# A first layer's opening and a gate's weights reordered: angles first, squares and masks on GpSimd, table loads by name

## The diff under test

- Loads: v's bias moves from the early tile to the late one; the first weights are loaded in two pieces; the experts' second bias (b2) is loaded after the second half of the experts' weights and not before the second layer's stores.
- Warm-up: the idle tile is cleared in two pieces, and TensorE's short matmuls wait for the first alone.
- Opening: the angles are finished on VectorE ahead of the first biased half; their sine is ahead of the first square on ScalarE; a one-column exponential stands where the table is to change; the logarithm of the second half is a function of its own, still behind the first squares; both halves of the first masks are made in one place; the coefficients come later.
- GpSimd squares the low half and makes the first round's masks (`spins`, `gains`), which VectorE did.
- Norms of v are taken at step 0, not 2, sums at steps 2 and 7, signs at 3 and 8 (before: 5, 6 and 6, 7); the scaling of v on GpSimd precedes its copies of the top head.
- The last copies of the twelve steps, and the waits ahead of the scores, are in another order.
- Gate: the two best are picked from the logits; their weights are (1 ± tanh(d/2))/2 with d the second logit less the first; ScalarE does a one-column Gelu first and the tangent behind the first expert's Gelus.

```diff
 EARLY, N_EARLY = columns(("bias_qk", QH), ("phase", 1), ("gates", DEPTH * QH * 4), ("weights", CIRCUITS),
-                         ("logits", CIRCUITS), ("xmask", COLS_X), ("quarter", 1), ("sign", 1), ("phase_out", 1), ("bias_v", E))
+                         ("logits", CIRCUITS), ("xmask", COLS_X), ("quarter", 1), ("sign", 1), ("phase_out", 1))
 LATE, N_LATE = columns(("bias_out", E), ("bias_v2", E), ("bias_o", E), ("ln1_w", 1), ("ln1_b", 1), ("bias_q2", 1),
                        ("bias_k2", 1), ("ln2_w", 1), ("ln2_b", 1), ("b1", N_EXP * FF_BLK), ("order", N_EXP),
-                       ("w_gate", N_EXP), ("fold", P))
+                       ("w_gate", N_EXP), ("fold", P), ("bias_v", E))
...
         SWAPPED_HEADS = (slice(4, 7, 2), slice(3, 8, 2), slice(0, 3, 2), slice(1, 2))
         STATES_OF_LAST = (2, 2, 4, 4)
-        V_NORMS, V_SUMS = 2, 5
+        V_NORMS, V_SUMS, V_SIGNS = 0, (2, 7), (3, 8)
...
         def _(sp):
             sp.dma_start(xT[:], a["xT"]).then_inc(d_xT, 16)
-            sp.dma_start(wqkvT[:], a["wqkvT"]).then_inc(d_wqkv, 16)
+            sp.dma_start(wqkvT[:, 0:2 * E], a["wqkvT"][:, 0:2 * E]).then_inc(d_wqkv, 16)
             sp.dma_start(bones[:], a["bones"]).then_inc(d_bones, 16)
+            sp.dma_start(wqkvT[:, 2 * E:], a["wqkvT"][:, 2 * E:]).then_inc(d_bones, 16)
             sp.dma_start(masks[:], a["masks"]).then_inc(d_masks, 16)
...
                                  v_scratch[q].rearrange("j (a y) d -> a j (y d)", y=ROWS_Y)).then_inc(s_v[k], 16)
-
-            sp.wait_ge(s_blocks_pool, N_CHUNK)
-            sp.wait_ge(s_top_block, NT)
-            sp.wait_ge(s_state, STEPS)
-            sp.wait_ge(s_top_last, 2)
-            sp.dma_start(b2[:], a["b2"].unsqueeze(0).to_broadcast([P, N_EXP, E])).then_inc(d_b2, 16)
...
             experts(1)
+            sp.wait_ge(s_blocks_pool, N_CHUNK)
+            sp.wait_ge(s_top_block, NT)
+            sp.wait_ge(s_state, STEPS)
+            sp.wait_ge(s_top_last, 2)
+            sp.dma_start(b2[:], a["b2"].unsqueeze(0).to_broadcast([P, N_EXP, E])).then_inc(d_b2, 16)
...
             nc.gpsimd.memset(Qblk[:], 0.0).then_inc(s_clear_q, 1)
+            pool.wait_ge(s_trig, 1)
+            pool.wait_ge(s_supin, 1)
+            pool.wait_ge(d_masks, 16)
+            spins(nc.gpsimd, 1)
+            pool.wait_ge(s_raw, 2)
+            nc.gpsimd.tensor_tensor(sq0[:, 0:4, :], raw[:, 0:4, :], raw[:, 0:4, :], ALU.mult).then_inc(s_sq_low, 1)
+            pool.wait_ge(s_gains, 1)
+            gains(nc.gpsimd, 1)
             pool.wait_ge(s_vb, 1)
             pool.wait_ge(s_r, 2)
             nc.gpsimd.tensor_tensor(vsq[:], vb[:], vb[:], ALU.mult).then_inc(s_vsq, 1)
-            pool.wait_ge(s_gained, 1)
             spins(nc.gpsimd, 2)
             gains(nc.gpsimd, 2)
+
+            pool.wait_ge(s_vinv, 1)
+            vh = vb[:].rearrange("p t (h d) -> p (t h) d", d=QD)
+            nc.gpsimd.tensor_tensor(vh, vh, vn[:].unsqueeze(2).to_broadcast([P, NT * QH, QD]), ALU.mult).then_inc(s_vn, 1)
+            pool.wait_ge(s_vn, 1)
+
             def other(r):
...
                 pool.wait_ge(s_top_last, half + 1)
-
-            pool.wait_ge(s_vinv, 1)
-            vh = vb[:].rearrange("p t (h d) -> p (t h) d", d=QD)
-            nc.gpsimd.tensor_tensor(vh, vh, vn[:].unsqueeze(2).to_broadcast([P, NT * QH, QD]), ALU.mult).then_inc(s_vn, 1)
             pool.wait_ge(s_clear_q, 1)
...
                 nc.tensor.matmul(ps[0:BLK, 7, 0:1], idle[:, 0:BLK], idle[:, 0:1], start=True, stop=True)
+            pe.wait_ge(s_warm, 2)
             warm(WARM[0], 7)
...
                     mm.then_inc(s_proj, 1)
-            pe.wait_ge(d_bones, 16)
-            for k, half in enumerate((1, 0)):
+            def sums_of_squares(k, half):
+
                 pe.wait_ge(s_sq_low if k else s_sq, 1)
                 nc.tensor.matmul(ps[:, SUM_BANKS[half], :], bones[:], sq0[:, 4 * half:4 * (half + 1), :], start=True,
                                  stop=True).then_inc(s_ss, 1)
+
+            pe.wait_ge(d_bones, 2 * 16)
+            sums_of_squares(0, 1)
             for q in range(NT):
...
             mm.then_inc(s_v_ps, 1)
-
+            sums_of_squares(1, 0)
...
                 swapped(c)
+            pe.wait_ge(s_top_block, NT)
+            pe.wait_ge(s_blocks_pool, N_CHUNK)
+            pe.wait_ge(s_blocks, N_CHUNK)
             pe.wait_ge(s_swapped, N_CHUNK)
-            pe.wait_ge(s_blocks, N_CHUNK)
             pe.wait_ge(s_blocks_dve, N_CHUNK)
-            pe.wait_ge(s_blocks_pool, N_CHUNK)
-            pe.wait_ge(s_top_block, NT)
...
             act.wait_ge(s_eps, 3)
             nc.scalar.activation(first_sin[:], eps[:], ACT.Sin)
+            act.wait_ge(s_ang, 1)
+            nc.scalar.activation(trig[:], ang[:], ACT.Sin).then_inc(s_trig, 1)
             act.wait_ge(s_raw, 1)
             nc.scalar.activation(sq0[:, 4:8, :], raw[:, 4:8, :], ACT.Square).then_inc(s_sq, 1)
-            act.wait_ge(s_ang, 1)
-            nc.scalar.activation(trig[:], ang[:], ACT.Sin).then_inc(s_trig, 1)
+            nc.scalar.activation(first_exp[:], eps[:], ACT.Exp)
             act.wait_ge(s_supin, 1)
             nc.scalar.activation(sup[:], sup[:], ACT.Exp).then_inc(s_supexp, 1)
-            def inverse_norms(k, half):
+            def logarithms(k, half):
                 act.wait_ge(s_ssmax, k + 1)
                 i = slice(4 * half, 4 * (half + 1))
                 nc.scalar.activation(inv[:, i, :], inv[:, i, :], ACT.Ln).then_inc(s_act, 1)
+
+            def inverse_norms(k, half):
+                i = slice(4 * half, 4 * (half + 1))
                 act.wait_ge(s_act, k + 1)
                 nc.scalar.activation(inv[:, i, :], inv[:, i, :], ACT.Exp, scale=-0.5).then_inc(s_inv, 1)
...
                     act.wait_ge(s_ss, 1)
                 nc.scalar.activation(sq0[:, CHUNKS[k], :], raw[:, CHUNKS[k], :], ACT.Square).then_inc(s_ctrl0, 1)
+            logarithms(0, 1)
             inverse_norms(0, 1)
             first_squares(0)
+            logarithms(1, 0)
             inverse_norms(1, 0)
...
                 squared(N_CHUNK + c - 1)
+                if c == 1:
+                    act.wait_ge(s_vss, 1)
+                    nc.scalar.activation(vn[:], vn[:], ACT.Ln).then_inc(s_act, 1)
+                    act.wait_ge(s_act, 3)
+                    nc.scalar.activation(vn[:], vn[:], ACT.Exp, scale=-0.5).then_inc(s_vinv, 1)
             for step in range(N_CHUNK, STEPS):
...
                     squared(step + N_CHUNK - 1)
-                if step == N_CHUNK:
-                    act.wait_ge(s_vss, 1)
-                    nc.scalar.activation(vn[:], vn[:], ACT.Ln).then_inc(s_act, 1)
-                    act.wait_ge(s_act, 3)
-                    nc.scalar.activation(vn[:], vn[:], ACT.Exp, scale=-0.5).then_inc(s_vinv, 1)
                 if step >= STEPS - N_CHUNK + 1:
...
             swapped_copy(2)
+            blocks(N_CHUNK - 1)
             swapped_copy(3)
-            blocks(N_CHUNK - 1)
...
                                      bias=l("ln2_b")).then_inc(s_hT, 1)
-            act.wait_ge(s_gmax, 1)
-            nc.scalar.activation(prob[:], prob[:], ACT.Exp).then_inc(s_gexp, 1)
+            nc.scalar.activation(first_gelu[:], eps[:], ACT.Gelu_apprx_tanh)
             for x in range(N_EXP):
...
                                          bias=late[:, n:n + 1]).then_inc(s_gelu, 1)
+                if x == 0:
+                    act.wait_ge(s_gmax, 1)
+                    nc.scalar.activation(best[:], best[:], ACT.Tanh, scale=0.5).then_inc(s_gexp, 1)
             nc.scalar.activation(first_sqrt[:], eps[:], ACT.Sqrt)
...
                 ins.then_inc(s_dve, 1)
                 dve.wait_ge(s_dve, done[0])
-            nc.vector.memset(idle[:], 0.0).then_inc(s_warm, 1)
+            nc.vector.memset(idle[:, 0:P], 0.0).then_inc(s_warm, 1)
+            nc.vector.memset(idle[:, P:], 0.0).then_inc(s_warm, 1)
             dve.wait_ge(d_early, 16)
             gates = e("gates").rearrange("p (n i w) -> p n i w", n=DEPTH, i=QH)
...
             then(nc.vector.tensor_scalar(turns[:], turns[:], MAGIC, None, ALU.subtract))
-            then(nc.vector.tensor_reduce(sup_sum[:, 0:1], e("logits"), AX, ALU.max))
-            nc.vector.tensor_scalar(sup[:], e("logits"), sup_sum[:, 0:1], None, ALU.subtract).then_inc(s_supin, 1)
-
             def biased(k, half):
...
                                         e("bias_qk")[:, i].unsqueeze(2).to_broadcast([P, 4, P]), ALU.add).then_inc(s_raw, 1)
-            biased(0, 1)
             for part in (TWO_PI_1, TWO_PI_2, TWO_PI_3):
...
             nc.vector.tensor_scalar(ang[:], ang[:], PI_BELOW, -PI_BELOW, ALU.min, ALU.max).then_inc(s_ang, 1)
+            biased(0, 1)
+            then(nc.vector.tensor_reduce(sup_sum[:, 0:1], e("logits"), AX, ALU.max))
+            nc.vector.tensor_scalar(sup[:], e("logits"), sup_sum[:, 0:1], None, ALU.subtract).then_inc(s_supin, 1)
             biased(1, 0)
-            dve.wait_ge(s_raw, 2)
```

(77 more changed lines are left out.)

## What the kernel has to compute

```python
def _entangle(state, gates):                 # three rounds over seven pairs of heads
    for depth in range(3):
        ctrl = abs(s1) ** 2
        rot = cos(theta / 2) * s2 + sin(theta / 2) * exp(1j * phi) * conj(s2)
        state = [ctrl * rot + (1 - ctrl) * s2, last head]
# q, k, v = x @ W_qkv.T + b_qkv, each head scaled to norm 1, times exp(1j * phases)
q_ent, k_ent = _entangle(q), _entangle(k)
coh = exp(1j * angle(sum(v, heads)))
# per circuit: |<q_ent, k_ent>|**2 over heads, softmax, sqrt, @ v * coh, clip; sum; @ W_out.T + b_out
x = layernorm(x + that)
# second layer: attention of 16 heads, then a mixture of 8 experts with the best two
probs = softmax(t @ w_gate); tw, ti = top_k(probs, 2); tw = tw / sum(tw)
out = sum over e of (sum of tw where ti == e) * (gelu(t @ w1[e] + b1[e]) @ w2[e] + b2[e])
```

## Where the time went without the edit

| | |
|---|---|
| time, median of 3 (lowest, highest) | 152.5 us (152.2, 156.34) |
| the profiled execution | 151.9 us |
| its span, page's core (cores 148.5 to 149.7) | 149.3 us |
| busy: PE, DVE, ACT, POOL | 122.2, 84.6, 83.3, 43.8 us |
| chain that ended last, by engine | PE 56%, ACT 17%, DVE 13%, issue 11% |
| granted clock, mean of the cores | 0.917 to 0.940 |

### Profiler output for the unedited kernel

One profiled execution on the slowest core, in us unless ns is written; L12 is line 12 of the kernel. 1 busy time (PEld: TensorE's weight loads), 2 busy tenths in 40 slices (PEclk: granted clock), 3 DMA queues, 4 the chain that ended last, 5 costly groups with the idle time before them and its releaser, 6 DMA issues.

```text
span 149.3 us, 4567 instructions; the slowest of 8 cores (148.5 to 149.7 us)
## 1 busy us (share of the span) xinstructions
PE 122.2 (82%) x1610; PEld 82.5 (55%) x1620; DVE 84.6 (57%) x224; ACT 83.3 (56%) x172; POOL 43.8 (29%) x76
## 2 busy tenths in 40 slices
PE   4986678886496479799998999998878999999970
PEld 5554564546455346464644344433344789999970
DVE  1469877983276871728775667771134574333363
ACT  3046787882434671253577969698603755555550
POOL 7200228673996019279023012222001000000000
PEclk9999999998555555999999999999999999999999
DMA  3960990144300002003249920000000000000001
GB/s 94 200 183 0 270 272 29 25 50 125 92 4 4 4 2 64 0 4 87 71 116 273 309 108 0 4 0 0 0 7 0 0 0 4 2 0 0 0 2 35
DMA packets 8703, 9.11 MB, mean 61 GB/s; under 512 B 4618, under 2 KB 7306, under 8 KB 8170
## 3 DMA queue, kind: packets, MB, share of 16 engines
q1 hardware_dynamic: 8538, 8.71, 21.3%
q10 hardware_dynamic: 144, 0.13, 0.4%
HBM read 7.85 MB, written 0.98 MB: 59 GB/s over the span
## 4 chain that ended last, share of the span: by engine, by line
PE 56%; ACT 17%; DVE 13%; issue 11%; DVEq 1%; ACTq 1%
PE ps L970 9%; PE ps L955 8%; PE ps L802 5%; PE ps L787 5%; PE ps L760 4%; PE ps L539 3%; PE ps L846 2%; ACT M L1034 2%; PE ps L572 2%; PE ps L709 2%; ACT ex L1079 2%; PE ps L670 2%; ACT probs L1177 2%; ACT M L1025 1%; PE ps L685 1%
## 5 line engine op out<-in xcount | busy, mean ns | idle before, releaser
L1496 DVE TENSOR_REDUCE neg_max<-ps 128x2 f32<-128x1024 f32 x16 | 19.2, 1222 | 7.2 <-PE ps L760 6.6
L1177 ACT ACTIVATE probs<-ps 128x512 f32<-128x512 f32 x32 | 18.4, 596 | 4.1 <-PE ps L787 3.1
L1205 ACT ACTIVATE Z<-ps,late_sb 128x256 f32<-128x256 f32 x32 | 13.1, 476 | 10.9 <-PE ps L955 10.7
L970 PEld LDWEIGHTS ps<-w_sb,Z 128*128 128x128 f32 x128 | 15.3, 192 | 1.2 <-issue 0.9
L970 PE MATMUL ps<-w_sb,Z 128*128 128x128 f32 x128 | 15.5, 275 | 0.5 <-ACT Z L1205 0.5
L955 PE MATMUL ps<-M,w_sb 128*128 128x256 f32 x64 | 15.1, 381 | 0.0
L539 PE MATMUL ps<-idle 128*128 128x512 bf16 x39 | 13.2, 464 | 1.9 <-issue 1.9
L1592 DVE SCALAR_TENSOR_TENSOR sq<-ps,weight,sq 128x128 f32<-128x128 f32 x16 | 5.5, 349 | 13.3 <-PE ps L970 13.3
L787 PE MATMUL ps<-Qs,states 128*128 128x256 bf16 x64 | 11.8, 274 | 1.0 <-ACT Qs L1165 0.3
L955 PEld LDWEIGHTS ps<-M,w_sb 128*128 128x128 f32 x64 | 11.6, 190 | 1.3
L802 PE MATMUL ps<-probs,Qblk 128*32 128x256 f32 x128 | 10.0, 389 | 0.0
(11 more groups left out here) (221 smaller groups left out, 240.6 us busy)
## 6 DMA issues: line engine op xcount, KB each, us to landing
w_sb<-w SPq DMA_DIRECT2D x4, 1024.0 KB, 9.4
states<-k_scratch SPq DMA_DIRECT2D x2, 288.0 KB
Z<-b SPq DMA_DIRECT2D x1, 512.0 KB, 5.1
k_scratch<-U SPq DMA_DIRECT2D x3, 128.0 KB
Qs<-q_scratch SPq DMA_DIRECT2D x2, 144.0 KB
late_sb<-late SPq DMA_DIRECT2D x1, 283.0 KB, 5.9
xT_sb<-xT SPq DMA_DIRECT2D x1, 256.0 KB, 3.5
x<-x_rows SPq DMA_DIRECT2D x1, 256.0 KB, 4.8
```

The costliest lines, as they stand in the source:

```text
L970: mm = nc.tensor.matmul(ps[:, down_banks(x)[q], 0:P], hidden[:, x % 2, f, q * P:(q + 1) * P], w2[:, x, f, :], start=f == 0, stop=f == FF_B ...
L1177: nc.scalar.activation(probs[:, g % 2, k, j:j + 2, :].rearrange("p j t -> p (j t)"), ps[:, TILE_BANKS[k % 2], :], ACT.Exp).then_inc(s_prob ...
L1205: nc.scalar.activation(hidden[:, x % 2, f, :], ps[:, bank, c:c + OWN], ACT.Gelu_apprx_tanh, bias=late[:, n:n + 1]).then_inc(s_gelu, 1)
L1496: nc.vector.tensor_reduce(neg_max[:, p % 2, j * NQ:(j + 1) * NQ], ps[:, 2 * (u % 2):2 * (u % 2) + 2, :], AX, ALU.max, negate=True).then_in ...
```

## On the chip

The kernel now needs 0.74% more time.

| | before | after |
|---|---|---|
| time, median (lowest, highest) | 152.47 us (152.2, 156.34) | 153.61 us (153.44, 153.83) |
| ratio, 95% interval | | 1.0074 [1.0044, 1.0103] |
| the profiled execution | 151.9 us | 153.44 us |
| span, page's core (all cores) | 149.3 us (148.5 to 149.7) | 151.6 us (151.0 to 151.6) |
| busy: PE, DVE, ACT, POOL | 122.2, 84.6, 83.3, 43.8 us | 129.3, 82.9, 83.9, 46.9 us |

The ratios leave out executions well above the others of their kernel, such as the one at 156.34 us, and those in which one die ran at a lower clock than the other.

The account below looks back on a forecast made before the run. Opening and rounds were taken as bound by a ScalarE, VectorE and TensorE chain, the experts by TensorE alone. Gains of 0.7 + 0.6 + 0.3 + 0.5 = 2.1 us gave 150.4 us, range 148.9 to 152.0 us.

Parts of the forecast that it names:

- so 0.5 us is gained, not 1.3: Gate: table load of 1.28 us goes ahead of the Gelus; TensorE stood for only 0.50 us, so 0.5 us gained.
- The opening: Low half's square moves to GpSimd, clamp about 0.6 us sooner, first logarithm near 11.1 rather than 11.81 us: 0.7 us gained.
- The angles: Opening: finishing the angles first costs nothing more, since their work is needed either way.
- The rounds: Clamp of v's norms (0.93 us) no longer holds back the product at 23.34 us; of about 0.9 us, 0.6 counted.
- The first sum of v: Rounds: it comes into the place of the clamp of v's norms and waits for GpSimd, which is now fuller.
- the last copies: End of the rounds: the last copy on ScalarE goes into a gap, an estimate of 0.3 us.
- The shorter chain of the gate's weights: Gate: it gains nothing, since VectorE waits for TensorE there.
- The strongest way to a slower end: GpSimd some 2 us late holds VectorE; tangent loads tables twice (2.6 us, half shows): about 155.8 us; slower by over 2%: 0.03.

## Review

### Why the forecast of a gain was wrong

**The main cause.** The changed gate loads the Gelu's table at the start of the experts' first matmuls and no longer in the midst of them (113.65 us, before 117.18). This took away a stop of 0.50 us on TensorE ahead of the first expert's second matmuls, and with unbroken work there the granted clock of the experts went from 1.00 to 0.81. On core 2, the experts took 33.2 us instead of 29.1. One wait that makes TensorE stand 0.72 us at the same place, all else as changed, gave 150.25 us instead of 153.61 us with a clock of 1.00. The two were timed on different occasions; by their ratios to the kernel before, 0.9881 and 1.0074, the wait is worth 1.9%, some 2.9 us. The gate's change alone made the kernel before 3.8 us slower (155.73 against 151.92 us), at 0.81; all the rest of the change without it made it 1.7 us faster (150.23 us), at 1.00. With a stop, put back in either way, all eight executions kept every core at or under 148.0 us; without it each of the changed kernel's six had at least four cores at 150.4 us and more.

**The step that failed** is "so 0.5 us is gained, not 1.3": the gate was priced as a stop removed at an unchanged clock. The stop did vanish, as forecast. But the experts' matmuls themselves, 29.3 - 0.72 = 28.6 us with the stop put back, took 33.2 us without it: 4.6 us for the 0.5 us that was saved. The forecast took it for granted that the experts' rate is theirs by right and that a change ahead of them only shifts them.

**The opening** was forecast to gain 0.7 us, since GpSimd takes a square out of VectorE's queue ahead of the clamp (the lower bound put on the sums of squares) that the first logarithm waits for. It gained 0.46 us (first logarithm at 11.35 instead of 11.81 us). The square no longer stands ahead of the clamp, as forecast, and the table load, forecast to end by about 11.0 us, ended at 10.51 us. But the clamp was to start about 0.6 us sooner than 11.03 us, and it started at 10.56, 0.47 us sooner: it then waited 1.08 us for TensorE's sum of squares, whose own input was ready only at 9.22 us. The angles were put first at no cost: the first biased half starts at 7.81 us, before at 7.84. The trace before already showed this sum ending at 10.50 us (9.40 + 1.10):

```profile
9.40 1.10 PE L560 MATMUL ps<-states,bones_sb 128*128 128x512 f32 x2 [0.84 <-ACT states L988]
```

**The rounds** were forecast to gain 0.6 us, since the clamp of v's norms leaves its place ahead of a product on VectorE. The product that it had held back starts 1.02 us sooner (22.32 instead of 23.34), 0.56 us more than the opening's 0.46. The clamp of v's norms is as long as before, 0.93 us, in its new form; it was moved to where the next product waits less, but not free of charge. The product now behind the clamp started only 0.12 us sooner (19.73 instead of 19.85); its factors were ready at 19.31 us, and the clamp ran until 19.70. The first sum of v, which was to wait for GpSimd, did not: it ran right behind a product, at 21.81 us.

**Both and the last copies** came to 1.40 us at the start of the first attention's scores on core 2 (33.49 instead of 34.89), 1.70 us in the mean of the eight cores, where 0.7 + 0.6 + 0.3 = 1.6 us had been added up. The 0.3 us for the last copies had no row behind it; between that product and the scores core 2 gained 1.40 - 1.02 = 0.38 us, of which the copies' own part is not shown. All the rest of the change without the gate measured 1.7 us as a whole, so the sum of these terms was well sized. That the changed kernel with the added wait took 150.25 us, near the 150.4 us forecast, is in part luck: the kernel before stood at 151.92 us beside it and not at the 152.5 us forecast from, and the forecast counted 0.5 us for a stop that this kernel has.

**The shorter chain of the gate's weights** on VectorE was said to gain nothing, and no gain shows: with the gate put back 150.23 us (stop of 0.50 us), with the changed gate and a stop of 0.72 us 150.25 us.

**The strongest way to a slower end** was put down to GpSimd's lateness and two table loads. Neither came: GpSimd ended the low square at 11.33 us, ahead of the second clamp at 13.41 us, which needs its sum, and the tangent behind the Gelus loaded nothing. The way that did come, the clock, was not among those thought of, although the profile before already showed TensorE at 1.00 and without a pause from 121 to 145 us, which made the clock there the thing with the most to lose.

**How the level could have been read beforehand.** The Trainium skill, page "TensorE: Matmul & The Clock Gate", under "Seeing it yourself", tells of a peak-current limiter that takes TensorE to 13/16 of its clock, 0.81, when three or more cores of a die run dense matmuls, and that operands of all zeros do not trip it. The level agrees with the trace (0.81 on eight cores). The run with zeros (1.00) goes the same way, though only the hidden tile was zero there and the first matmuls multiplied real values. A reader of that page would have had a rival with its level beside it, an estimate of 25 / 0.81 = 31 us for the 25 us of unbroken experts, near 6 us more; 4.6 us was measured. But the kernel before ran the same matmuls on all cores at 1.00 in the profiled execution, so the load alone does not decide; with a stop of 0.5 us at its start the clock was kept.

Left open: why so short a stop keeps the clock, whether one elsewhere or a shorter one would do, and what sets the clock to 0.81. Only the stop ahead of the second matmuls was tried, at 0.50 and 0.72 us. Nor is it shown that a stop always keeps the clock: one of seven executions of the kernel before, which has the stop, took 161.41 us with one die at mean clocks of 0.809 to 0.831, and no trace of it was kept. And the parts do not add up to the whole: 3.8 - 1.7 = 2.1 us, where the whole change cost 1.1 us.

### What to carry to other kernels

Before a short stop of TensorE is taken out ahead of a long dense stretch on all cores, read the granted clock of that stretch, and price the case that it falls as well: here 0.5 us of waiting held 4 us. Time a change of several parts by part, since a gain of 1.7 us and a loss of 3.8 us, each measured alone, stood behind a difference of 0.7%. And after any change compare the clock by stretch before the order of the instructions: the same rows, 21% longer (4.24 against 3.51 us for a pair), are not a matter of waits.

### What the runs showed of the hardware

- **A granted clock between TensorE's two levels.** Beside 1.00 (2.4 GHz) and 0.50 (1.2 GHz, for instance from 49 to 61 us before and from 45 to 58 us after) the experts ran at 0.81. The clock fell there from 1.00 within 2 us and stayed to the end of the matmuls.
- **It need not take a whole die.** In one timed execution of the changed kernel cores 0, 1, 4 and 5 had spans of 151.1 to 151.7 us with mean clocks of 0.881 to 0.904, and cores 2, 3, 6 and 7 145.9 to 147.1 us with 0.918 to 0.952: the same program on the cores with the higher clock is 4 to 6 us shorter. The metric takes the slowest core, so it hardly differs (153.58 us). Four cores of a die go together by the page "TensorE: Matmul & The Clock Gate" of the Trainium skill, under "Seeing it yourself"; these means show two of each die, and the measurement decides. Of the other five executions, three had the lower clocks on one die alone, one on all eight cores and one on six of them.
- **It depends on the data.** With zeros as the hidden tile, and the same instructions, the clock stayed at 1.00 and the kernel took 148.83 us.
- **A small instruction of VectorE ends with one of GpSimd.** The clamp of 128x32 elements took 0.93 us in both kernels, in two forms, and each time it ended 0.04 us after a masking product of GpSimd: 22.49 + 0.93 = 23.42 beside 22.44 + 0.94 = 23.38 us before, 18.77 + 0.93 = 19.70 beside 18.71 + 0.95 = 19.66 us after. In the kernel with zeros it started later within the product (19.14 beside 19.04 us), took 0.90 us and again ended 0.05 us after it. That GpSimd holds the clamp is read from these times; no run had the clamp without the product. Before and after:

```profile
22.44 0.94 POOL L345 TENSOR_TENSOR sq<-masks_sb,gain_of 128x448 f32<-128x448 f32 x1
...
18.71 0.95 POOL L348 TENSOR_TENSOR sq<-masks_sb,gain_of 128x448 f32<-128x448 f32 x1
```

The Trainium skill, page "GPSIMD Engine Reference", section "1. Specifications", says that GpSimd shares its interfaces to the on-chip memory with VectorE and contends with instructions in a two-port mode or with two inputs there. The trace fits this for the clamp; the reduction of 128x512 just before it, also beside GpSimd's work, took 0.67 us, no more than VectorE's other instructions of that size (0.69 us).

- **The tangent shares the table of the Gelu by tanh.** No load stands between the two (0.20 us for the tangent). A load took 1.28 us each time, as in the Trainium skill's page "ScalarE: Activation LUTs", section "What `ACT_TABLE_LOAD` costs"; the further 1.38 us of draining that it adds is not seen here, where ScalarE ends its last activation at 112.83 + 0.81 = 113.64 us, the load starts at 113.65, and the next activation starts 0.01 us after its end (113.65 + 1.28 = 114.93, then 114.94 us).
